# Graph attention on eight cores: projection passes that begin with the turned tiles still in SBUF, and a deeper first pass

### Which function is being tuned?

```python
h = relu(layernorm(x))                      # x [4096, 1024]
seq = (h @ W_seq).reshape(N, H, DH)         # 16 heads of 64
score1 = einsum('nhd,d->hn', seq, a1); score2 = einsum('nhd,d->hn', seq, a2)
scores = leaky_relu(score1[:, :, None] + score2[:, None, :], 0.2) + (1 - adj) * -65500
hidden = einsum('hij,jhd->ihd', softmax(scores), seq).reshape(N, D)
x = x + elu(hidden @ W_out + b_out)
```

### What was edited?

- Pass c goes through the tiles from tile 32 - 3c on (`turned_at`, `place`): it begins with the three turned tiles that the pass before left in SBUF. 87 instead of 96 tiles are loaded again, and the order in which a block's scores are known (`seen`) moves with it.
- x is loaded into eight buffers (in `seq_y`) instead of three, up to seven tiles ahead. The chunks of adj have a staging area of their own with four buffers, all are loaded in the first pass, each chunk contiguous in HBM, and 15 of the 16 are converted ahead of the first all-reduce.
- ScalarE does the norm of tile q+2 ahead of the high half of tile q+1. A high and a low half are one operation each of 1024 columns instead of two of 512. The turned tiles alternate between two pairs of PSUM banks.
- The small operations that make scale and shift are done for two tiles at once from tile 5 on.
- The products and sums for score2 of pass 1 (`take_b0`) are both done by VectorE, two tiles in one operation; before, GpSimd multiplied and VectorE summed, tile by tile.
- a1 and a2 are loaded as rows and spread over the partitions by one matmul.

```diff
-X_SLOTS = 3
+X_SLOTS = 8
 XN_SLOTS = 2
 ADJ_CHUNK = 2
-ADJ_SLOTS = 3
+ADJ_SLOTS = 4
 ADJ_CHUNKS = T // ADJ_CHUNK
-ADJ_EARLY = 12
...
+STEP = T - HT_SLOTS
+def turned_at(q):
+    return STEP * (q // T) + q % T
+def tile_at(q):
+    return turned_at(q) % T
+def place(c, t):
+    return (t + HT_SLOTS * c) % T
+def seen(c, b):
+    return c * T + max(place(c, t) for t in range(BLK * b, BLK * (b + 1))) + 1
+def last_use(v):
+    return v + HT_SLOTS * min(NP - 1, v // STEP)
+def slot(v):
+    return (v - STEP) % (HT_SLOTS_0 if v < T else HT_SLOTS)
+def stored(t):
+    return 16 * sum(slot(p) == slot(t) for p in range(t + 1))
...
+SPREAD = {0: (2, 3), 1: (4,), 2: (5, 6), 3: (7,), 4: (8, 9)} | {q: (q + 5,) for q in range(5, T - 5)}
+SCALES = [(t,) for t in range(5)] + [tuple(range(t, min(t + 2, T))) for t in range(5, T, 2)]
+SCALE_OF = {t: i for i, group in enumerate(SCALES) for t in group}
+AT_ONCE = 7
+SPREAD_IN = {t: q for q, tiles in SPREAD.items() for t in tiles}
+ROOTS, SCALED_LATER = {}, {}
+for i in range(2, len(SCALES)):
+    q = SPREAD_IN[SCALES[i][-1]]
+    ROOTS.setdefault((q, "behind") if i < AT_ONCE else (q + 1, "ahead"), []).append(i)
+    if i >= AT_ONCE:
+        SCALED_LATER[q + 1] = i
...
-        known = c * T + BLK * (b + 1)
+        known = seen(c, b)
         if u < 3:
             for j in range(BLK):
                 compared[known + (4 + j // 2 if u == 2 else 6 + j)].append((u, j))
         else:
-            n = max(at[u - COMPARE_LEAD], known + (b == NB - 1)) if u > COMPARE_LEAD else T + u - 2
+            n = max(at[u - COMPARE_LEAD], known + (known == join)) if u > COMPARE_LEAD else T + u - 2
...
-ADJ_AT = tuple(4 + 2 * n for n in range(ADJ_EARLY)) + tuple(range(T - 3, T + 1))
+ADJ_AT = tuple(2 + 29 * n // 15 for n in range(ADJ_CHUNKS))
...
+        x_in = seq_y[:].rearrange("p h t d -> p (h t d)")[:, 0:X_SLOTS * D].rearrange("p (s d) -> p s d", s=X_SLOTS)
+        acc_f = acc_sb[:].rearrange("p s h t m d -> p (s h t m d)")
+        xn = (acc_f[:, 0:D], acc_f[:, D:2 * D])
         hidT_f = hidT[:].rearrange("p k x i -> p (k x i)").bitcast(F32)
-        acc_f = acc_sb[:].rearrange("p s h t m d -> p (s h t m d)")
-        x_in = hidT_f[:, 0:X_SLOTS * D].rearrange("p (s d) -> p s d", s=X_SLOTS)
-        xn = (hidT_f[:, X_SLOTS * D:(X_SLOTS + 1) * D], acc_f[:, 0:D])
-        adj_stage = vals_f[:, 0:ADJ_SLOTS * ADJ_CHUNK * OWN].rearrange("p (s j i) -> p s j i", s=ADJ_SLOTS, j=ADJ_CHUNK)
-        b_prod = acc_f[:, D:D + 2 * BCOL[0]].rearrange("p (s h d) -> p s h d", s=2, d=DH)
-        adj_late = hidT_f[:, 0:4 * D].rearrange("p (s j i) -> p s j i", s=4, j=ADJ_CHUNK)
+        adj_stage = hidT_f[:, 0:ADJ_SLOTS * ADJ_CHUNK * OWN].rearrange("p (s i) -> p s i", s=ADJ_SLOTS)
+        b_prod = ex[:].rearrange("p m h t -> p (m h t)")[:, 0:2 * BCOL[0]].rearrange("p (h t d) -> p h t d", h=CH[0], t=2)
+        lo_f = lo_part[:].rearrange("p a b m d -> p (a b m d)")
+        a_rows, ones_f = lo_f[0:1, 0:2 * DH], lo_f[0:1, 2 * DH:2 * DH + P]
...
+        xTs = (xT[:, 0:2, :], acc[:, 2:4, :])
...
-                def load_hT(q):
-                    t = q % T
-                    if q < 2 * T:
+                def load_hT(v):
+                    t, old = v % T, v - HT_SLOTS
+                    if v < 2 * T:
                         sp.wait_ge(hT_stored[slot(t)], stored(t))
-                    if q < T + HT_SLOTS:
-                        old = max(p for p in range(T) if slot(p) == slot(q))
-                        sp.wait_ge(y_done, old + 1)
-                        sp.wait_ge(hT_stored[slot(q)], stored(old))
+                    sp.wait_ge(y_done, last_use(old) + 1)
+                    if old < T:
+                        sp.wait_ge(hT_stored[slot(old)], stored(old))
                     else:
-                        sp.wait_ge(y_done, q - HT_SLOTS + 1)
-                    if q >= T + HT_SLOTS:
-                        sp.wait_ge(hT_loaded[slot(q)], loaded(q - HT_SLOTS))
-                    sp.dma_start(hT[:, slot(q)].rearrange("p x k n -> p (x k n)"), hT_d[t]).then_inc(hT_loaded[slot(q)], 16)
+                        sp.wait_ge(hT_loaded[slot(old)], loaded(old))
+                    sp.dma_start(hT[:, slot(v)].rearrange("p x k n -> p (x k n)"), hT_d[t]).then_inc(hT_loaded[slot(v)], 16)
...
+                    sp.dma_start(adj_stage[:, n % ADJ_SLOTS], adj[n]).then_inc(adj_loaded[n % ADJ_SLOTS], 16)
...
-                for t in range(2, 5):
+                    sp.dma_start(a_rows[:, n * DH:(n + 1) * DH], a.rearrange("(o d) -> o d", o=1)).then_inc(a_loaded, 16)
+                for t in range(1, 7):
                     load_x(t)
                 for n, (q, u) in enumerate(ITEMS):
                     if q is not None and q < T:
                         store_hT(q)
-                        if q + 5 < T:
-                            load_x(q + 5)
+                        if q + 7 < T:
+                            load_x(q + 7)
                     for i in range(ADJ_CHUNKS):
                         if ADJ_AT[i] == n:
                             load_adj(i)
                     if n == A_FROM + IT + 3:
                         load_arow(0)
-                    if q is not None and T <= q + 2 < Q:
-                        load_hT(q + 2)
+                    for v in range(T, STEP * (NP - 1) + T):
+                        if last_use(v - HT_SLOTS) + 1 == n:
+                            load_hT(v)
...
-                def take_b0(t):
-                    pool.wait_ge(y0_taken, t + 1)
-                    if t >= 2:
-                        pool.wait_ge(b0_taken, t - 1)
-                    pool.tensor_tensor(b_prod[:, t % 2], seq_x[:, :, t, 0:DH], a12[:, 1:2, :].to_broadcast([P, CH[0], DH]), ALU.mult
-                                       ).then_inc(b_prod_made, 1)
-                pool.wait_ge(a12_loaded, 32)
-                for q in range(T):
-                    for n in range(ADJ_EARLY):
-                        if ADJ_AT[n] + 2 == q:
-                            make_adj(n)
-                    take_b0(q)
+                for n in range(ADJ_CHUNKS - 1):
+                    make_adj(n)
+                    if n == ADJ_CHUNKS - 3:
+                        pool.wait_ge(xn_made, T)
+                        pool.memset(seq_y[:, :, :, DH:DC], 1.0).then_inc(ones_made, 1)
                 top_of_all(0)
-                for n in range(ADJ_EARLY, ADJ_CHUNKS):
-                    make_adj(n)
+                make_adj(ADJ_CHUNKS - 1)
...
                 def turn(t, n):
                     pe.wait_ge(xn_made, t + 1)
-                    if t:
-                        pe.wait_ge(lo_made, 2 * (t - 1) + n + 1)
+                    if t >= 2:
+                        pe.wait_ge(lo_made, t - 1)
                     for k in range(K // 2):
                         c = n * K // 2 + k
-                        i = pe.transpose(xT[:, n, k * P:(k + 1) * P], xn[t % XN_SLOTS][:, c * P:(c + 1) * P], ident[:])
+                        i = pe.transpose(xTs[t % 2][:, n, k * P:(k + 1) * P], xn[t % XN_SLOTS][:, c * P:(c + 1) * P], ident[:])
                     i.then_inc(turned, 1)
...
-                    c, t = divmod(q, T)
-                    if c == 0:
-                        pe.wait_ge(lo_made, 2 * t + 2)
+                    c, v = q // T, turned_at(q)
+                    if v < T:
+                        pe.wait_ge(lo_made, v + 1)
                     else:
-                        pe.wait_ge(hT_loaded[slot(q)], loaded(q))
-                        if t == 0:
+                        pe.wait_ge(hT_loaded[slot(v)], loaded(v))
+                    if c:
+                        if q % T == 0:
...
-                        if q + 1 < T:
+                        if 0 < q and q + 1 < T:
                             turn(q + 1, 0)
                             turn(q + 1, 1)
                         project(q)
-                        if t == (A_FROM if c == 0 else 0) + IT + 1:
+                        if q == 0:
+                            turn(1, 0)
+                            turn(1, 1)
+                            pe.wait_ge(a_loaded, 32)
+                            pe.wait_ge(ones_f_made, 1)
+                            pe.matmul(acc[:, 0, 0:2 * DH], ones_f, a_rows, start=True, stop=True).then_inc(a_spread, 1)
...
-                def take_hi(t, n):
-                    act.wait_ge(turned, 2 * t + n + 1)
+                                   scale=scale[:, s:s + 1]).then_inc(xn_made, 1)
+                def take_hi(t):
+                    act.wait_ge(turned, 2 * t + 2)
                     if t >= HT_SLOTS_0:
                         act.wait_ge(y_done, t - HT_SLOTS_0 + 1)
                         act.wait_ge(hT_stored[slot(t)], stored(t - HT_SLOTS_0))
-                    ks = slice(n * K // 2, (n + 1) * K // 2)
-                    act.activation(hTs[slot(t)][:, 0, ks, :], xT[:, n, :].rearrange("p (k n) -> p k n", n=P), ACT.Relu
-                                   ).then_inc(hi_made, 1)
```

(158 more changed lines are left out.)

83 lines of the change are left out of this document (35 added, 48 removed).

### What did one profiled run look like?

One profiled execution on the slowest core, in us unless ns is written; L12 is line 12 of the kernel. 1 busy time (PEld: TensorE's weight loads), 2 busy tenths in 40 slices (PEclk: granted clock), 3 DMA queues, 4 the chain that ended last, 5 costly groups with the idle time before them and its releaser, 6 DMA issues.

```text
span 727.8 us, 18846 instructions; the slowest of 8 cores (718.9 to 727.8 us)
## 1 busy us (share of the span) xinstructions
PE 674.4 (93%) x7682; PEld 585.5 (80%) x7682; DVE 545.6 (75%) x1127; ACT 522.2 (72%) x921; POOL 75.2 (10%) x61
## 2 busy tenths in 40 slices
PE   2999978986799999999999999997999999998997
PEld 2667756664689999999999999997999999688752
DVE  5889788873898897664888776538798695788825
ACT  4556667683789888882897778618988886599714
POOL 0134353451510000000000000000000000000000
PEclk9999999999899999999999999998999999999999
DMA  7799797979433243332633333436465555000002
GB/s 195 227 297 283 243 317 256 258 242 295 141 99 121 88 131 103 102 119 88 214 111 114 130 100 119 131 118 216 148 222 171 150 186 190 16 2 2 1 1 117
DMA packets 31224, 110.37 MB, mean 152 GB/s; under 512 B 3729, under 2 KB 3729, under 8 KB 30882
## 3 DMA queue, kind: packets, MB, share of 16 engines
q1 hardware_dynamic: 31138, 109.17, 47.6%
HBM read 90.25 MB, written 18.91 MB: 150 GB/s over the span
## 4 chain that ended last, share of the span: by engine, by line
PE 45%; issue 25%; DVE 13%; ACT 9%; DMA 6%; SPq 1%; POOL 0%; POOLq 0%; ACTq 0%; DVEq 0%
PE acc L581 19%; PE yb L507 7%; PE yb L509 7%; PE yb L508 7%; DMA hidT<-x 6%; ACT m L701 4%; DVE stats L826 3%; DVE prod L969 1%; DVE hT L850 1%; ACT vals L719 1%; PE acc L564 1%; DVE vals L977 1%; PE acc L566 1%; PE acc L565 1%; DMA a_by_head<-aT 1%
## 5 line engine op out<-in xcount | busy, mean ns | idle before, releaser
L701 ACT ACTIVATE m<-arow,bs 128x512 int8<-128x512 f32 x512 | 321.0, 707 | 3.4 <-PE acc L581 3.3
L581 PE MATMUL acc<-vals,m 128*128 128x130 f16 x4096 | 250.8, 220 | 3.7 <-DVE vals L977 3.6
L581 PEld LDWEIGHTS acc<-vals,m 128*128 128x128 fp8e4 x4096 | 244.6, 97 | 6.4 <-DVE vals L977 4.4
L507 PE MATMUL yb<-wy,hT 128*128 128x260 f16 (+1 forms) x512 | 136.3, 266 | 14.7 <-DMA hT<-hT_by_tile 9.1
L509 PE MATMUL yb<-wy,hT 128*128 128x260 f16 (+1 forms) x512 | 135.7, 265 | 0.0
L508 PE MATMUL yb<-wy,hT 128*128 128x260 f16 (+1 forms) x512 | 135.6, 265 | 0.0
L507 PE MATMUL yb<-wx,hT 128*128 128x260 f16 (+1 forms) x400 | 113.2, 283 | 0.0
L509 PE MATMUL yb<-wx,hT 128*128 128x260 f16 (+1 forms) x400 | 113.2, 283 | 0.0
L508 PE MATMUL yb<-wx,hT 128*128 128x260 f16 (+1 forms) x400 | 113.2, 283 | 0.0
L719 ACT ACTIVATE vals<-prod 128x520 f16<-128x520 f32 x128 | 75.2, 638 | 45.4 <-PE acc L581 29.8
L977 DVE SCALAR_TENSOR_TENSOR vals<-vals,prod 128x520 f16<-128x520 f16 x128 | 84.3, 700 | 10.9 <-ACT vals L719 10.9
(11 more groups left out here) (135 smaller groups left out, 869.7 us busy)
## 6 DMA issues: line engine op xcount, KB each, us to landing
hT<-hT_by_tile SPq DMA_DIRECT2D x96, 512.0 KB, 3.8
hidT<-x SPq DMA_DIRECT2D x32, 512.0 KB, 7.2
hT_by_tile<-hT SPq DMA_DIRECT2D x18, 512.0 KB, 8.8
vals<-adj SPq DMA_DIRECT2D x12, 512.0 KB, 8.7
arow<-a_by_head SPq DMA_DIRECT2D x16, 256.0 KB, 4.7
wst<-w_out SPq DMA_DIRECT2D x8, 512.0 KB, 5.3
hT_by_tile<-prod SPq DMA_DIRECT2D x7, 512.0 KB, 8.5
hT_by_tile<-hid SPq DMA_DIRECT2D x7, 512.0 KB, 8.8
```

Of the source, the lines that this page charges most:

```text
L507: pe.matmul(y, left[:, 0, k, :], hi[:, k, c0:c1], start=k == 0, stop=False)
L581: i = pe.matmul(acc[:, it, m * 2 * DC:(m + 1) * 2 * DC], mask[:, j, it * P:(it + 1) * P], vals[:, u % V_SLOTS, j, m].rearrange("p x d -> p ...
L701: i = act.activation(m1[:, u % M1_SLOTS, j, :].bitcast(I8), arow[:, h % AROW_SLOTS, :], ACT.Sign, bias=bs[:, h, b * BLK + j:b * BLK + j + 1])
```

### How fast was the old version?

| what | value |
|---|---|
| median of the runs | 728.19 us |
| profiled execution, its own time | 729.71 us |
| span of its slowest core (core 6) | 727.8 us |
| busy: TensorE, weight load, VectorE, ScalarE, GpSimd | 674.4, 585.5, 545.6, 522.2, 75.2 us |
| chain that ended last | PE 45%, issue 25%, DVE 13%, ACT 9%, DMA 6% |
| HBM read, written | 90.25 MB, 18.91 MB |

### What was expected?

No engine was taken as full in the first pass; coupling between loads, ScalarE and VectorE bound it, while TensorE filled the later passes. Sum: 728 - 9 (first pass) - 5 (join) + 1 (later joins) = 715 us, range 704 to 726.

### Did it help?

Run time went up by 1.2%.

The changed kernel takes 737.24 us (median of 4 runs, 736.5 to 737.54) against 727.8 us before (4 runs): ratio 1.0125, 95% interval 1.0109 to 1.0141. It is slower by 9.4 us; 715 us was forecast. The profiled execution's slowest core has a span of 734.7 us (727.8 before). Of the last experiment's four executions one, 762.56 us, is left out of the times given there: in it the cores of one die had a lower clock.

What follows compares the result with a forecast made beforehand.

Steps and rivals of the forecast that it cites:

- a tile of the first pass at 4.4 us: First pass: a tile was expected to go from 4.65 us to about 4.4 us, with TensorE busy 4.2 us of it.
- x buffers: First pass: eight instead of three were to take late loads, 10.6 us to land, off the chain; no separate gain given.
- the coupling: First pass, no engine full: late x loads and VectorE's waits for ScalarE's halves were read as the cause of idle time.
- The 9 us: First pass: the gain forecast over 32 tiles from the faster pace, some 9 us.
- VectorE's load: First pass: GpSimd's product adds about 0.41 us a tile, merging gives about as much back, total near 4.1 us.
- the strongest way to a slower kernel: VectorE paces the first pass at 4.9 us a tile, bunched comparisons stall attention; about 734 us; chance of slower 0.10.
- Merged operations: First pass: whole-tile operations were to loosen engine waits; merged low halves and scale operations to offset about 0.41 us on VectorE.
- The limit of 310 GB/s: First pass: DMA moves about 44 MB, 142 us at this rate, judged tight but enough.
- The join: First pass to attention: GpSimd reaches the all-reduce some 3 to 5 us earlier, so about 5 us come back.
- The later passes: After the first join: TensorE is full and they keep their time; bunched comparisons at later joins may cost 1 us.
- The turned tiles kept in SBUF: At the join: alone they save little, since attention waits for the all-reduce; no size given.

Runs made afterwards that it cites:

- the last experiment: The changed kernel with the norm of tile q+2 and the square root both put behind the high half of tile q+1: 714.64 us, ratio 0.983 to the kernel before.

### Why was the prediction wrong?

The forecast was 715 us, by 9 us less in the first pass, 5 us less at the join of the first pass with the attention and 1 us more later. The kernel took 737.24 us, 9.4 us more than before. In the first pass ScalarE takes the square root of a variance (the root) and normalises the tile (the norm); once the tile is turned, it writes the high half, and VectorE then the low half.

**The step that failed: a tile of the first pass at 4.4 us.** The prediction reckoned that no engine was full in that pass, that eight x buffers, whole-tile operations and alternating PSUM banks loosen the coupling, and that the pace would move from 4.65 us a tile towards TensorE's own 4.2 us. It costed the operations and not their order in ScalarE's queue. From tile 6 to 26 a tile went from 4.8 to 5.4 us, and the last low half of the pass starts 20 us later. (The 9 us were also 8 by the prediction's own terms, 0.25 us over 32 tiles.)

**The main cause is the order on ScalarE: square root, norm, high half.** The root of a pair of tiles needs a variance that VectorE makes only behind the low half of the tile before; while ScalarE waits for it (3.3 us), the high half of the next tile, whose input is ready (turned by TensorE until 96.67 us in the case shown by the timeline, and begun at 100.86), stands behind it, with the norm (1.23 us) between. VectorE then idles up to 2.31 us in every second tile for that high half. With nothing changed but the root put behind the high half, the kernel took 715.9 us, 21.3 us less than the changed kernel, two tiles took 8.9 us instead of 10.85, and VectorE's waits for high halves between 50 and 150 us went from 18.9 us to 0.7 us. With only the norm put behind the high half it took 724.6 us and the longest wait was 1.2 us; with both behind it, 714.6 us, which can't be told from the root alone behind. So the norm ahead costs mainly together with the root's wait. The kernel before also waited for the variance at its root, but its high half came directly behind, in halves, and VectorE filled the gap with a sum and the scale of the next tile: its longest wait for a high half from 50 to 150 us was 1.0 us, and all of them together 6.9 us. By the Trainium skill, Perfetto Trace Analysis, section "Tensor Engine Instruction (MATMUL, LD_WEIGHTS)", the queues of ScalarE, VectorE and GpSimd are strictly first in, first out. The trace agrees: ScalarE stood idle for 3.34 us until the root started at 99.62 us, and the high half, ready since 96.67 us, started only behind root and norm.

**VectorE's load: near right in size, and not the cause.** The prediction put GpSimd's product at 0.41 us a tile on VectorE and named a first pass paced by VectorE as the strongest way to a slower kernel. The product took 0.39 us a tile (778 ns for two), and from tile 6 to 26 VectorE was busy 4.21 us a tile before and 4.24 us in the changed kernel, so merging gave about as much back as the prediction reckoned ("near 4.1"). With the product back on GpSimd two tiles still took 10.85 us and the kernel 743.8 us. The time ended on the side of that warning, but by another mechanism.

**Merged operations: a small cost, counted as a gain.** A high half over 1024 columns takes 1.00 us and its two halves took 1.06 together, a low half 1.22 for 1.29. Merging saves 0.06 to 0.07 us on each engine and makes VectorE wait for a whole high half before it starts. With the halves back, the kernel took 731.6 us, 5.6 us less; the low half of tile 6 started 4.4 us earlier, and two tiles took 10.6 us instead of 10.85.

**x buffers: small, and not tried alone.** VectorE's wait for x between 50 and 150 us was 3.2 us before and is gone in the changed kernel; but with eight buffers and the fast pace that the root behind the high half gives, it is there again, 2.6 us. No run puts the three buffers back, so what the eight are worth isn't shown. The 10.6 us of DMA in the chain of waits were the latency of a load, and the wait for it on VectorE was at most 2.5 us there. The limit of 310 GB/s that the prediction drew from DMA showed in the fast kernel: with the root behind the high half, DMA is busy all the time at 312 GB/s from 100 to 150 us.

**The join: right in mechanism, undersized.** Forecast 5 us back, measured 11.8 us from the last low half to the first attention matmul (29.3 to 17.5 us). Attention needs an all-reduce on GpSimd. Before, it started 12.5 us after GpSimd's last product, which ended at 170.3 us, with no data to wait for, and VectorE waited 12.0 us for it. After the change VectorE waits 1.1 us. The prediction took GpSimd to reach the all-reduce 3 to 5 us earlier, and measured against VectorE's maximum it does so 5.0 us earlier (5.9 us ahead of it, 0.9 before). What it left out is that the 12.5 us would shrink too: here the all-reduce starts 6.5 us after GpSimd's last work. With the products put back on GpSimd the gap was 7.8 us, VectorE waited 6.9 us for the all-reduce, and the first attention matmul came 8.3 us later (209.8 against 201.5 us). With the root behind the high half, and so a fast pass, 7.65 us lie between GpSimd's last mask and the all-reduce, VectorE waits 2.2 us, and the join takes 20.1 us, 9.2 less than before the change. By the Trainium skill, GPSIMD Engine Reference, section "2.1 Instruction dispatch", the first call to a freshly loaded kernel pays a load of instruction memory of approximately 6 us with no instruction to be seen in the profile, counted from the record MODIFY_POOL_CONFIG. In the traces here the all-reduce starts 12.3 us after that record in the kernel before (170.5 to 182.8 us), 7.5 us with the root behind the high half (164.9 to 172.4 us), and 6.3 us in the changed kernel (186.4 to 192.7 us), the end of which is the wait for the maximum. The first two are above the page's figure, and the measurement decides.

**The later passes: near right.** Forecast 1 us more, measured 1.3 us less from the first attention matmul to the end.

**The turned tiles kept in SBUF.** TensorE waited 9.1 us for reloaded turned tiles before and not at all after the change, and HBM reads fell from 90.25 to 85.46 MB. The prediction put this part at little by itself. No run takes it back alone, so what it is worth isn't shown.

**A match that would be luck.** With the root behind the high half the kernel takes 715.9 us, close to the 715 us forecast, but the terms differ: by the two profiles the first pass is 1.4 us shorter (9 forecast), the join 9.2 us shorter (5 forecast) and the rest 2.4 us shorter (1 longer forecast). Its pace, 4.5 us a tile, is near the 4.4 us reckoned, but the low half of tile 6 starts 9.3 us later than before, which takes back most of what the faster tiles behind it give.

What stays open: the low half of tile 6 starts 9.25 us later than before, and 9.3 us later with the root behind the high half. High and low half in two operations each give 4.4 us of it back and the norm behind the high half 2.8 us, in separate runs; whether they add, and what the rest is (tile 1 is turned only behind the first projection, and its statistics start behind the weights, at 15.73 us and not at 11.82), was not tried. Nor is it shown why the all-reduce took 12.5 us to start in the kernel before and 8.1 us or less in the others. DMA was busy all of that time there and 0.41 to 0.53 of it in the others; no run changes that alone.

### What carries over to other kernels?

When operations are moved in a software pipeline, write down for each engine queue what each item waits for, and look for an item that waits for a late producer ahead of one whose input is ready: busy times don't show it, a row of waits of one constant length does (2.31 us in seven of nine here). A ring through two in-order queues sets a pace that no engine's load explains; take the non-urgent members (the root and norm of later tiles) out of it before counting gains from fewer or larger operations. Give GpSimd nothing to do just ahead of an all-reduce, and leave it 8 us or more between (7.6 to 8.1 us where the gap showed in the changed kernels, 12.5 us in the kernel before).

### What did the runs show of the hardware?

- GpSimd paid at the first switch between elementwise operations and the all-reduce, in both directions: 7.6 to 8.1 us ahead of the all-reduce in the four kernels in which its data was there before it started and it still did not start (12.5 us in the kernel before), 6.7 to 8.5 us ahead of the mask behind it. The time passes without the data being there: in the changed kernel GpSimd was free 5.9 us before the maximum was done, and the all-reduce started 0.6 us after it.
- One operation of 1024 columns in place of two of 512 that follow each other saves only 0.06 us on ScalarE and 0.07 us on VectorE.
- Where the first tiles came slowly, the granted clock was lower too: from 25 to 50 us TensorE was busy 23.5 us and granted 1.00 of full speed (2.4 GHz) before, busy 21.4 us and granted 0.86 in the changed kernel, busy 20.2 us and granted 0.77 with the root behind the high half. Means below 1 are stretches in which part was at the lower level of 1.2 GHz. What this cost in time isn't shown.
